# Attention weights from the positive part of the score, one wide VectorE operation per half, and the softmax denominator inverted in columns

## The chip, the cores and the metric

The kernel runs on one core of a Trainium2 chip. The metric is the device time of one execution in microseconds; with several runs the median counts. TensorE (PE) multiplies matrices and writes PSUM banks; VectorE (DVE), ScalarE (ACT) and GpSimd (POOL) work elementwise; each engine runs its own instruction stream, and streams meet only at semaphores.

## The reference, cut to what matters

The program is a small graph network: two graph-attention layers, linear attention, and mixtures of experts. The change touches the attention weights of the two graph-attention layers, and what follows them in the first one (4 heads, 512 features each, 1250 nodes):

```python
h = (x @ W).reshape(N, heads, d_out)
as_n = jnp.einsum('nhd,hd->nh', h, a_src)
ad_n = jnp.einsum('nhd,hd->nh', h, a_dst)
e = jax.nn.leaky_relu(as_n[src] + ad_n[dst], 0.2)
e_max = jax.lax.stop_gradient(jax.ops.segment_max(e, dst, num_segments=N))
ex = jnp.exp(e - e_max[dst])
denom = jax.ops.segment_sum(ex, dst, num_segments=N)
alpha = ex / (denom[dst] + 1e-16)
out = jax.ops.segment_sum(alpha[:, :, None] * h[src], dst, num_segments=N)
h = jax.nn.elu(out + b)        # between layer 1 and layer 2
```

## The kernel before

The graph is held dense: CT[source, destination] is the number of edges. A weight matrix P[source, destination] = count x exp(e - max) is built per head in five **chunks** of 250 destinations (IC), each in two **halves** q of 5 source tiles of 125 (HT), so one half is a 125 x 1250 block of the scratch U.

One half runs through four engines. TensorE first turns two columns of coefficients into rows that lie on all partitions (`coef_rows`, L804), and ScalarE copies them from the bank (L1165, `ab_rows`). Then, per half: ScalarE writes five lines "0.2 x source + row 1" (`lines`, L1172); VectorE takes the maximum with "source + row 0" in five operations of 125 x 250 (`exponents`, L1764); ScalarE takes the exponential of the whole half (`exponential`, L1177); VectorE multiplies by the counts (`counted`, L1771, P_ready). From there ScalarE writes the fp16 high part (`high_part`, L1155), while GpSimd adds the five tiles up for the denominator (`sums`, L1434, P_sums) and subtracts for the low part (L1437, P_low).

For chunk c TensorE computes the denominator in one fp32 product with a matrix of ones (`den1`, 128 x 250: the sum stands on every partition), then four **aggregations** (`agg1`, f = 0 to 3, 30 products of 250 columns each, L610 to L612), then `w2` for chunk c - 1 (48 products of 384 columns, four banks). TensorE's groups take six PSUM banks in turn, in the order of the list `pe_groups`; a group waits until the bank's previous user is released (`freed`). VectorE inverts the denominator (L1828, L1830: 128 x 250), then for each f scales the aggregation (`elu_in`, L1781), forms min(x + b, 0) (L1783), waits for ScalarE's exponential and positive part of it (L1220, L1221), and adds and splits the result into high and low parts (`elu_out`, L1791, L1793, L1795). `w2_rows` (L1805) adds the w2 banks of the chunk before and releases them. Between these, at f = 0 and 2 stands `exponents` and at f = 1 and 3 `counted` for halves that are needed one or two chunks later (LEAD = 3). In the first two chunks of head 0 and in head 3 VectorE also does `neighbours` (L1729, the running minimum).

The order on every engine is the order in which the code is written; nothing is scheduled by a planner.

Of the kernel before, what the change touches and what calls it, by code (L numbers as in the profile page):

```python
# [51 lines left out]
def pe_groups():  # L52
# [27 lines left out]
    for h in range(H1):  # L80
        g += [("h1", h, t) for t in range(T)]
        if h == 0:
            g += [("max1", 0, i) for i in range(3)]
        for c in range(NC):
            g += [("den1", h, c)] + [("agg1", h, c, f) for f in range(FC)]
            if h == 0 and c == 1:
                g += [("max1", h_, i) for h_ in range(1, H1) for i in range(3)]
            if c:
                g += [("w2", h, (c - 1) * TC + t, i) for t in range(TC) for i in range(2)]
        g += [("w2", h, (NC - 1) * TC + t, i) for t in range(TC) for i in range(2)]  # L90
# [51 lines left out]
def build(nc, x, src, dst, W1, a1_src, a1_dst, b1, W2, a2_src, a2_dst, b2, Wqkv, bqkv, Wp, bp, rf,  # L142
          ln_w, w_router, wi, wo, Wg1, bg1, w_qkv, w_proj, in_g, in_b, out_g, out_b, Wg, F1w, F1b, F2w, F2b, out):
    with ExitStack() as ctx:
# [69 lines left out]
        Ac = misc(40, "p (h t) -> p h t", h=4)  # L214
# [378 lines left out]
        def _(pe):  # L593
# [35 lines left out]
            def close(ins):  # L629
                ins.then_inc(filled_sem, 1)  # L630
# [185 lines left out]
            for h in range(H1):
# [217 lines left out]
        def _(act):  # L1034
# [122 lines left out]
            def lines(q):  # L1157
# [41 lines left out]
            for h in range(H1):  # L1199
                for t in range(T) if h else ():  # L1200
                    high(("h1", h, t), Hh[0][0:TP, t, :], lambda b: b[0:TP, :])
                for c in range(NC):
                    u = h * NC + c
                    for f in range(FC):
# [14 lines left out]
                        act.wait_ge(sem("elu_in"), n + 1)  # L1219
                        do(A(elu_m[n % 2][:, :], elu_m[n % 2][:, :], ACT.Exp))  # L1220
# [301 lines left out]
        def _(v):  # L1522
# [210 lines left out]
            def coef_columns(h, key, dcol):  # L1733
# [10 lines left out]
                do(V.tensor_tensor(Ac[0:TP, h, :], AS[0:TP, :, dcol], Mx[0:TP, h, :], ALU.subtract))  # L1744
# [13 lines left out]
            def exponents(q):  # L1758

                u, h0 = q // 2, q % 2 * HT  # L1760
                col = u // NC if u < H1 * NC else 0
                v.wait_ge(sem("lower_lines"), (q + 1) * HT)
                for t in range(h0, h0 + HT):
                    do(V.scalar_tensor_tensor(U[0:TP, t, :], ab_rows[u % 2][0:TP, 0, :], AS[0:TP, t, col:col + 1], U[0:TP, t, :], ALU.add, ALU.max),  # L1764
                       sem("exponents") if t == h0 + HT - 1 else None)

            def counted(q):

                h0, c = q % 2 * HT, q // 2 % NC
                v.wait_ge(sem("exps"), q + 1)  # L1770
# [3 lines left out]
            def elu_in(h, c, f):  # L1774
# [406 lines left out]
```

## Time and profile before

| | us |
|---|---|
| three runs | 2609.99, 2614.15, 2617.36 |
| median | 2614.15 |
| profiled execution | 2611.02 |
| its span, first to last instruction | 2609.3 |

The profiled execution lies 3.1 us under the median. Rows of the profile name an engine, a line of the kernel and a tile; "x5" is a count of instructions merged in one row; a bracket at the end of a row is idle time of that engine before it, and who ended it. The clock column is the granted TensorE clock as a share of full speed.

### The profile page before, as it was taken

Reading aid. Unit: us, or ns where it says so; the run is one execution under the profiler, and the core shown is the slowest. Engines: PE = TensorE matmul, PEld = TensorE weight load, DVE = VectorE, ACT = ScalarE, POOL = GpSimd, SP = SyncE. Lnnn points to the kernel's source line nnn. Section 1 sums busy time; section 2 is a strip of 40 time slices with the busy share of each in tenths; the row PEclk is TensorE's granted clock in tenths of the full one; section 3 lists DMA queues with packets and bytes.
Section 4 is the critical chain, followed back from the end, with each engine's and each line's share of the span. In section 5 each row is a group of like instructions: output and inputs, shape, how many; then the busy total and the mean of one; then the engine's idle time right before and its main releaser. Section 6 shows DMA issues by size and latency. Waiting matters only on the chain.

```text
span 2609.3 us, 37247 instructions
## 1 busy us (share of the span) xinstructions
PE 2047.1 (78%) x13540; PEld 1574.2 (60%) x13540; DVE 1485.0 (57%) x3001; ACT 704.4 (27%) x1389; POOL 763.3 (29%) x719
## 2 busy tenths in 40 slices
PE   3968988899427897887887588499789999793991
PEld 2734645566316775666666476466668888683771
DVE  4586567755798659569479775611286123661101
ACT  2532223201433334244244343200132001320110
POOL 3650002001543435445333253500105130601002
PEclk9989899999668998999998788599699999895996
DMA  6210000111600000100000002267602010005553
GB/s 180 77 49 13 13 13 25 39 69 37 214 6 13 22 10 13 31 7 19 19 13 1 32 28 79 87 234 274 174 1 85 13 49 1 1 9 184 183 194 135
DMA packets 98788, 172.73 MB, mean 66 GB/s; under 512 B 20177, under 2 KB 62577, under 8 KB 98635
## 3 DMA queue, kind: packets, MB, share of 16 engines
q1 hardware_dynamic: 83675, 131.88, 15.3%
q0 software_dynamic: 12800, 32.85, 4.3%
q10 hardware_dynamic: 2160, 5.90, 0.6%
q8 instruction: 104, 1.70, 0.3%
q14 instruction: 49, 0.40, 0.1%
HBM read 134.61 MB, written 37.38 MB: 66 GB/s over the span
## 4 chain that ended last, share of the span: by engine, by line
PE 55%; DVE 27%; ACT 5%; issue 5%; DMA 2%; SPq 2%; POOL 2%; DVEq 1%; POOLq 0%; ACTq 0%
PE bank L610 12%; PE bank L611 12%; PE bank L612 12%; PE bank L606 12%; DVE WK L1764 5%; PE bank L695 3%; DVE WK L1578 3%; DVE WK L1795 3%; DVE WK L1771 2%; DVE R2t L1729 2%; ACT WK L1172 2%; PE bank L639 1%; DVE R1t L1791 1%; DVE WK L1793 1%; DVE WK L1830 1%
## 5 line engine op out<-in xcount | busy, mean ns | idle before, releaser
L610 PE MATMUL bank<-WK 125*128 125x250 f16 x800 | 230.1, 288 | 77.6 <-DVE R1t L1781 31.6
L1434 POOL TENSOR_TENSOR WK<-WK 125x250 f32<-125x250 f32 x225 | 175.1, 778 | 356.6 <-DVE WK L1771 342.9
L611 PE MATMUL bank<-WK 125*128 125x250 f16 x800 | 228.5, 286 | 0.0
L612 PE MATMUL bank<-WK 125*128 125x250 f16 x800 | 227.7, 285 | 0.0
L1764 DVE SCALAR_TENSOR_TENSOR WK<-MISC,WK 125x250 f32<-125x250 f32 x250 | 171.9, 752 | 51.8 <-ACT WK L1172 51.8
L1659 DVE TENSOR_SCALAR CTt<-CTt 125x125 f16 x416 | 125.4, 301 | 56.7 <-issue 36.2
L1437 POOL TENSOR_TENSOR WK<-WK 125x1250 f16<-125x1250 f32 x50 | 135.0, 2700 | 70.8 <-ACT WK L1155 70.8
L1660 DVE TENSOR_SCALAR R1t<-CTt,MISC 125x500 f16 x416 | 151.6, 365 | 0.0
L610 PE MATMUL bank<-CTt,RTt 128*125 128x384 f16 x360 | 120.2, 334 | 31.1 <-DVE RTt L1576 29.5
L610 PEld LDWEIGHTS bank<-WK 125*128 125x128 f16 x800 | 82.0, 102 | 98.0 <-issue 45.3
L1042 ACT ACTIVATE WK<-bank 125x512 f16<-125x512 f32 (+2 forms) x172 | 86.6, 572 | 177.3 <-PE bank L612 162.6
L695 PE MATMUL bank<-R1t,CTt 125*125 x416 | 106.4, 394 | 33.0 <-DVE R1t L1660 24.3
L610 PE MATMUL bank<-CTt,WK 128*125 128x384 f16 x320 | 107.3, 335 | 16.2 <-DVE WK L1795 16.2
L611 PE MATMUL bank<-CTt,RTt 128*125 128x384 f16 x360 | 119.3, 331 | 0.0
L612 PE MATMUL bank<-CTt,RTt 128*125 128x384 f16 x360 | 119.2, 331 | 0.0
L1400 POOL CAST WK<-WK 128x768 f16<-128x768 f32 x18 | 16.2, 897 | 332.9 <-PE bank L612 331.1
L610 PE MATMUL bank<-R2t,WK 125*128 125x64 f16 (+1 forms) x440 | 94.4, 266 | 16.5 <-DVE WK L1578 14.1
L611 PE MATMUL bank<-CTt,WK 128*125 128x384 f16 x320 | 107.2, 335 | 0.0
L612 PE MATMUL bank<-CTt,WK 128*125 128x384 f16 x320 | 106.9, 334 | 0.0
L606 PE MATMUL bank<-WK 128*128 128x64 f32 (+2 forms) x530 | 99.5, 349 | 9.4 <-ACT WK L1249 4.8
L1972 DVE COPY WK<-bank 64x384 f32<-64x384 f32 x32 | 17.6, 550 | 156.1 <-PE bank L606 156.1
L695 PEld LDWEIGHTS bank<-R1t,CTt 125*125 x416 | 57.2, 138 | 79.5 <-issue 57.7
(363 smaller groups left out, 5689.0 us busy)
## 6 DMA issues: line engine op xcount, KB each, us to landing
CTt<-in_L_ffn_W_dram POOLq DMA_DIRECT2D x16, 1152.0 KB, 9.9
WK<-in_L_ffn_wi_dram SPq DMA_DIRECT2D x11, 1152.0 KB, 5.8
WK<-in_L_ffn_wo_dram SPq DMA_DIRECT2D x11, 1152.0 KB, 8.7
WK<-scr_in SPq DMA_DIRECT2D x24, 384.0 KB, 3.2
R1t<-in_L_gnn_W_dram SPq DMA_DIRECT2D x64, 128.0 KB, 2.2
WK<-in_L_mix_W_qkv_dram SPq DMA_DIRECT2D x18, 384.0 KB, 3.5
scr_in<-CTt SPq DMA_DIRECT2D x1, 6912.0 KB, 29.6
WK<-in_L_mix_w_qkv_dram SPq DMA_DIRECT2D x18, 384.0 KB, 3.2
```

What stands on the lines that cost most here:

```text
L606: return nc.tensor.matmul(o, lhsT, rhs, start=first, stop=last)
L610: nc.tensor.matmul(o, lhsT[0], rhs[0], start=first, stop=False)
L611: nc.tensor.matmul(o, lhsT[0], rhs[1], start=False, stop=False)
L612: return nc.tensor.matmul(o, lhsT[1], rhs[0], start=False, stop=last)
L695: ins = nc.tensor.matmul(ps[0:TP, 0:500], lo_ring[0:TP, bass.ds(slot * 252 + 126 * q, TP)], key_ring[0:TP, bass.ds(slot * 1000 + 500 * q, ...
L1042: do(A(o, view(bank(*key)), func, **kw), sem("high_made"))
L1434: do(g.tensor_tensor(S, U[0:TP, 0, :] if t == 1 else S, U[0:TP, t, :], ALU.add), sem("P_sums") if t == t0 + HT - 1 else None)
L1437: do(g.tensor_tensor(Pm[u % 2][1][0:TP, part, :], U[0:TP, part, :], Pm[u % 2][0][0:TP, part, :], ALU.subtract), sem("P_low"))
L1578: do(V.scalar_tensor_tensor(o, b, scalar, hi, op, ALU.subtract), freed(*key))
L1659: V.tensor_scalar(lo_ring[0:TP, bass.ds(slot * 252 + 126 * q, TP)], iota16[0:TP, 0:TP], lo_cols[0:TP, bass.ds(g + NG * q, 1)], None, ALU.i ...
L1660: ins = V.tensor_scalar(key_ring[0:TP, bass.ds(slot * 1000 + 500 * q, 500)], iota16[0:TP, 0:500], key_cols[0:TP, bass.ds(g + NG * q, 1)], ...
L1764: do(V.scalar_tensor_tensor(U[0:TP, t, :], ab_rows[u % 2][0:TP, 0, :], AS[0:TP, t, col:col + 1], U[0:TP, t, :], ALU.add, ALU.max), sem("ex ...
```

## The change

The score is written another way: leaky_relu(s + d) - max = 0.8 x relu(s + d) + 0.2 x s + (0.2 x d - max).

* `lines` on ScalarE becomes five Relu operations of "row 0 + source", row 0 being the plain destination coefficient (so the tile `Ac` goes).
* `exponents` on VectorE becomes one operation of 125 x 1250: 0.8 x U + row 1, with row 1 repeated over the five tiles.
* `exponential` on ScalarE becomes five operations of 125 x 250, with 0.2 x s as their bias; `counted` waits for all five.
* `den1` becomes two fp32 products that leave the sums as two columns of 125; VectorE inverts 125 x 2 numbers (`rd2`); a new group `rden1`, two fp32 products after aggregation f = 0, spreads them over the partitions, and VectorE copies that bank to `rden`. TensorE waits for `den_inverse` before it.
* `elu_in` loses its second operation (L1783); ScalarE takes exp(z + b) and relu(z + b) directly; `elu_out` applies min(.., 1) and the -1 in its three operations.

```diff
-            g += [("den1", h, c)] + [("agg1", h, c, f) for f in range(FC)]
+            g += [("den1", h, c), ("agg1", h, c, 0), ("rden1", h, c)] + [("agg1", h, c, f) for f in range(1, FC)]
...
-                    close(mm(ps[:, 0:IC], ones[0:TP, :], Sp[u % 2][0:TP, :], True, True))
+                    for t in range(TC):
+                        ins = mm(ps[0:TP, t:t + 1], Sp[u % 2][0:TP, t * TP:(t + 1) * TP], ones[0:TP, 0:1], True, True)
+                    close(ins)
...
+                        if f == 0:
+                            pe.wait_ge(sem("den_inverse"), u + 1)
+                            ps = group("rden1", h, c)
+                            for t in range(TC):
+                                ins = mm(ps[:, t * TP:(t + 1) * TP], rd2[0:TP, t:t + 1].to_broadcast([TP, 128]), ident[0:TP, 0:TP], True, True)
+                            close(ins)
...
-                    do(A(U[0:TP, t, :], ab_rows[u % 2][0:TP, 1, :], ACT.Identity, bias=AS2[0:TP, t, col:col + 1]), sem("lower_lines"))
+                    do(A(U[0:TP, t, :], ab_rows[u % 2][0:TP, 0, :], ACT.Relu, bias=AS[0:TP, t, col:col + 1]), sem("upper_parts"))
...
-                do(A(U[0:TP, h0:h0 + HT, :], U[0:TP, h0:h0 + HT, :], ACT.Exp), sem("exps"))
+                for t in range(h0, h0 + HT):
+                    do(A(U[0:TP, t, :], U[0:TP, t, :], ACT.Exp, bias=AS2[0:TP, t, col:col + 1]), sem("exps"))
...
-                v.wait_ge(sem("lower_lines"), (q + 1) * HT)
-                for t in range(h0, h0 + HT):
-                    do(V.scalar_tensor_tensor(U[0:TP, t, :], ab_rows[u % 2][0:TP, 0, :], AS[0:TP, t, col:col + 1], U[0:TP, t, :], ALU.add, ALU.max),
-                       sem("exponents") if t == h0 + HT - 1 else None)
+                v.wait_ge(sem("upper_parts"), (q + 1) * HT)
+                part = U[0:TP, h0:h0 + HT, :]
+                do(V.scalar_tensor_tensor(part, part, 0.8, ab_rows[u % 2][0:TP, 1, :].unsqueeze(1).to_broadcast([TP, HT, IC]), ALU.mult, ALU.add), sem("exponents"))
...
-                do.settle()
-                do(V.tensor_scalar(elu_m[n % 2][:, :], elu_z[n % 2][:, :], b1c[:, h * FC + f:h * FC + f + 1], 0.0, ALU.add, ALU.min), sem("elu_in"))
...
-                    do(V.tensor_scalar(rden[:, :], bank("den1", h, c)[:, 0:IC], 1e-16, None, ALU.add), freed("den1", h, c))
+                    do(V.tensor_scalar(rd2[0:TP, :], bank("den1", h, c)[0:TP, 0:TC], 1e-16, None, ALU.add), freed("den1", h, c))
                     do.settle()
-                    do(V.reciprocal(rden[:, :], rden[:, :]))
+                    do(V.reciprocal(rd2[0:TP, :], rd2[0:TP, :]), sem("den_inverse"))
+                    filled(v, "rden1", h, c)
+                    do(V.tensor_copy(rden[:, :], bank("rden1", h, c)[:, 0:IC]), freed("rden1", h, c))
```

VectorE at the start of chunk 3 of head 1, before (lines of the kernel before):

```order
1148 L1828 TENSOR_SCALAR WK<-bank 128x250
1149 L1830 RECIPROCAL WK<-WK 128x250
1150 L1781 TENSOR_TENSOR R1t<-bank,WK 128x250
1151 L1783 TENSOR_SCALAR R1t<-R1t,MISC 128x250
1152 L1764 SCALAR_TENSOR_TENSOR WK<-MISC,WK 125x250 x5
1153 L1781 TENSOR_TENSOR R1t<-bank,WK 128x250
1154 L1783 TENSOR_SCALAR R1t<-R1t,MISC 128x250
1155 L1771 SCALAR_TENSOR_TENSOR WK<-WK,CTt 125x1250
1156 L1791 SCALAR_TENSOR_TENSOR R1t<-R1t 128x250
```

The same place in a chunk of the changed kernel (its own line numbers; L1774 is the wide operation, L1839 the copy of the spread denominator):

```order
1192 L1835 TENSOR_SCALAR MISC<-bank 125x2
1193 L1837 RECIPROCAL MISC<-MISC 125x2
1194 L1839 COPY WK<-bank 128x250
1195 L1790 TENSOR_TENSOR R1t<-bank,WK 128x250
1196 L1774 SCALAR_TENSOR_TENSOR WK<-WK,MISC 125x1250
1197 L1790 TENSOR_TENSOR R1t<-bank,WK 128x250
1198 L1780 SCALAR_TENSOR_TENSOR WK<-WK,CTt 125x1250
1199 L1798 SCALAR_TENSOR_TENSOR R1t<-R1t 128x250
```

Between the reciprocal and the first scaling there is now a copy that needs TensorE; five operations became one, and the operation after each scaling is gone.

TensorE in chunk 3 of head 1, before: the end of w2, the coefficient rows, the denominator, and the first products of the aggregations, which run on without a break for 120 products:

```order
4537 L612 MATMUL bank<-CTt,WK 125x384
4538 L606 MATMUL bank<-MISC 125x125 x4
4539 L606 MATMUL bank<-WK,MISC 128x250
4540 L610 MATMUL bank<-WK 128x250
4541 L611 MATMUL bank<-WK 128x250
```

After, the same chunk; the rows left out are the 30 products of aggregation f = 0:

```order
4545 L611 MATMUL bank<-CTt,WK 125x384
4546 L605 MATMUL bank<-MISC 125x125 x4
4547 L605 MATMUL bank<-MISC,WK 125x1 x2
4548 L609 MATMUL bank<-WK 128x250
...
4577 L611 MATMUL bank<-WK 128x250
4578 L605 MATMUL bank<-MISC 128x125 x2
4579 L609 MATMUL bank<-WK 128x250
```

The new pair in row 4578 stands between f = 0 and f = 1 and waits for VectorE's reciprocal, so f = 1 to 3 stand behind that wait.

## Rows read from the trace of the kernel before

**Rows 1.** The page: busy time by engine
```profile
PE 2047.1 (78%) x13540; PEld 1574.2 (60%) x13540; DVE 1485.0 (57%) x3001; ACT 704.4 (27%) x1389; POOL 763.3 (29%) x719
```

**Rows 2.** Stretches: length, busy us (count) PE, PEld, DVE, ACT, POOL, clock, DMA
```profile
718.50:795.98 77.48, 15.71 (x122) 12.82 (x122) 76.17 (x86) 31.60 (x51) 40.17 (x34) 0.59 0.04 10
1316.72:1480.40 163.68, 121.31 (x864) 99.51 (x862) 149.30 (x223) 74.97 (x119) 57.51 (x49) 0.86 0.01 2
1511.00:1600.00 89.00, 88.14 (x544) 74.21 (x544) 62.69 (x105) 37.73 (x63) 44.11 (x44) 0.98 0.02 6
```

**Rows 3.** VectorE in time, chunk 3 of head 1: start, length, operation
```profile
1026.98 0.41 DVE L1828 TENSOR_SCALAR WK<-bank 128x250 f32<-128x250 f32 x1
1027.42 1.72 DVE L1830 RECIPROCAL WK<-WK 128x250 f32<-128x250 f32 x1
1029.17 0.42 DVE L1781 TENSOR_TENSOR R1t<-bank,WK 128x250 f32<-128x250 f32 x1
1029.63 0.35 DVE L1783 TENSOR_SCALAR R1t<-R1t,MISC 128x250 f32<-128x250 f32 x1
1029.89 2.03 DVE L1764 SCALAR_TENSOR_TENSOR WK<-MISC,WK 125x250 f32<-125x250 f32 x5
...
1033.24 1.46 DVE L1771 SCALAR_TENSOR_TENSOR WK<-WK,CTt 125x1250 f32<-125x1250 f32 x1 [0.60 <-ACT WK L1177]
...
1038.60 5.03 DVE L1764 SCALAR_TENSOR_TENSOR WK<-MISC,WK 125x250 f32<-125x250 f32 x5 [1.17 <-ACT WK L1172]
...
1046.47 1.46 DVE L1771 SCALAR_TENSOR_TENSOR WK<-WK,CTt 125x1250 f32<-125x1250 f32 x1
...
1051.23 2.65 DVE L1795 TENSOR_TENSOR WK<-R1t,WK 128x250 f16<-128x250 f32 x1
1053.80 1.94 DVE L1805 TENSOR_TENSOR R2t<-R2t,bank 125x384 f32<-125x384 f32 x4
```

**Rows 4.** ScalarE in the same chunk
```profile
1036.48 2.08 ACT L1172 ACTIVATE WK<-MISC 125x250 f32<-125x250 f32 x5
...
1043.66 1.25 ACT L1177 ACTIVATE WK<-WK 125x1250 f32<-125x1250 f32 x1 [4.41 <-DVE WK L1764]
```

**Rows 5.** GpSimd in the same chunk
```profile
1034.78 3.92 POOL L1434 TENSOR_TENSOR WK<-WK 125x250 f32<-125x250 f32 x5 [9.85 <-DVE WK L1771]
1038.66 2.83 POOL L1437 TENSOR_TENSOR WK<-WK 125x1250 f16<-125x1250 f32 x1
```

**Rows 6.** TensorE in time, first aggregation product after an idle time
```profile
996.95 0.28 PE L610 MATMUL bank<-WK 125*128 125x250 f16 x1 [3.12 <-DVE R2t L1805]
1025.72 0.39 PE L610 MATMUL bank<-WK 125*128 125x250 f16 x1 [4.80 <-DVE R2t L1805]
```

**Rows 7.** TensorE alone in stretches: busy us (count), granted clock
```profile
1037.32:1045.12 7.80, 7.80 (x50) 1.00 0.07 19
1029.70:1033.50 3.80, 3.80 (x37) 0.99 0.00 0
1054.40:1060.50 6.10, 6.10 (x30) 0.50 0.00 0
```

**Rows 8.** TensorE, the four fp32 products of the coefficient rows (8 records)
```profile
1014.42 1.03 PE L606 MATMUL bank<-MISC 125*125 125x125 f32 x8
```

**Rows 9.** VectorE, denominator in columns as layer 2 inverts it
```profile
1515.30 0.16 DVE L1868 TENSOR_SCALAR MISC<-bank 125x2 f32<-125x2 f32 x1
1515.49 0.17 DVE L1870 RECIPROCAL MISC<-MISC 125x2 f32<-125x2 f32 x1
```

**Rows 10.** VectorE, last chunk of head 3: its start, and the next w2 sums
```profile
1444.83 0.42 DVE L1828 TENSOR_SCALAR WK<-bank 128x250 f32<-128x250 f32 x1
...
1457.62 1.01 DVE L1805 TENSOR_TENSOR R2t<-R2t,bank 125x384 f32<-125x384 f32 x2
```

**Rows 11.** VectorE, head 0 chunk 0, under a long GpSimd operation
```profile
737.88 2.07 DVE L1783 TENSOR_SCALAR R1t<-R1t,MISC 128x250 f32<-128x250 f32 x1
739.87 3.27 DVE L1764 SCALAR_TENSOR_TENSOR WK<-MISC,WK 125x250 f32<-125x250 f32 x5
```

More of the change, by code:

```diff
@@ L213, in build @@
         Mx = misc(40, "p (h t) -> p h t", h=4)
-        Ac = misc(40, "p (h t) -> p h t", h=4)
         Bc = misc(40, "p (h t) -> p h t", h=4)
@@ L808, in coef_rows @@
                 ps = PS[6 + u % 2]
-                for a, col in enumerate((Ac, Bc)):
+                for a in range(2):
                     for t in range(TC):
                         tt = c * TC + t
-                        ins = mm(ps[0:TP, (a * TC + t) * TP:(a * TC + t + 1) * TP], col[0:TP, h, tt:tt + 1].to_broadcast([TP, TP]),
+                        col = Bc[0:TP, h, tt:tt + 1] if a else AS[0:TP, tt, 4 + h:5 + h]
+                        ins = mm(ps[0:TP, (a * TC + t) * TP:(a * TC + t + 1) * TP], col.to_broadcast([TP, TP]),
                                  ident[0:TP, 0:TP], True, True)
@@ L1176, in exponential @@
                 act.wait_ge(sem("exponents"), q + 1)
-                do(A(U[0:TP, h0:h0 + HT, :], U[0:TP, h0:h0 + HT, :], ACT.Exp), sem("exps"))
+                u = q // 2
+                col = u // NC if u < H1 * NC else 0
+                for t in range(h0, h0 + HT):
+                    do(A(U[0:TP, t, :], U[0:TP, t, :], ACT.Exp, bias=AS2[0:TP, t, col:col + 1]), sem("exps"))
             def h2_high(t):
@@ L1218, in _ @@
                         n = u * FC + f
-                        act.wait_ge(sem("elu_in"), n + 1)
-                        do(A(elu_m[n % 2][:, :], elu_m[n % 2][:, :], ACT.Exp))
+                        emptied(act, "agg1", h, c, f)
+                        do(A(elu_m[n % 2][:, :], elu_z[n % 2][:, :], ACT.Exp, bias=b1c[:, h * FC + f:h * FC + f + 1]))
                         do(A(elu_z[n % 2][:, :], elu_z[n % 2][:, :], ACT.Relu, bias=b1c[:, h * FC + f:h * FC + f + 1]), sem("elu_parts"))
@@ L1743, in coef_columns @@
                 do.settle()
-                do(V.tensor_tensor(Ac[0:TP, h, :], AS[0:TP, :, dcol], Mx[0:TP, h, :], ALU.subtract))
                 return do(V.tensor_tensor(Bc[0:TP, h, :], AS2[0:TP, :, dcol], Mx[0:TP, h, :], ALU.subtract))
@@ L1760, in exponents @@
                 u, h0 = q // 2, q % 2 * HT
-                col = u // NC if u < H1 * NC else 0
-                v.wait_ge(sem("lower_lines"), (q + 1) * HT)
-                for t in range(h0, h0 + HT):
-                    do(V.scalar_tensor_tensor(U[0:TP, t, :], ab_rows[u % 2][0:TP, 0, :], AS[0:TP, t, col:col + 1], U[0:TP, t, :], ALU.add, ALU.max),
-                       sem("exponents") if t == h0 + HT - 1 else None)
+                v.wait_ge(sem("upper_parts"), (q + 1) * HT)
+                part = U[0:TP, h0:h0 + HT, :]
+                do(V.scalar_tensor_tensor(part, part, 0.8, ab_rows[u % 2][0:TP, 1, :].unsqueeze(1).to_broadcast([TP, HT, IC]), ALU.mult, ALU.add), sem("exponents"))
             def counted(q):
                 h0, c = q % 2 * HT, q // 2 % NC
-                v.wait_ge(sem("exps"), q + 1)
+                v.wait_ge(sem("exps"), (q + 1) * HT)
                 do(V.scalar_tensor_tensor(U[0:TP, h0:h0 + HT, :], U[0:TP, h0:h0 + HT, :], 1.0, CT[0:TP, h0:h0 + HT, c * IC:(c + 1) * IC],
@@ L1790, in elu_out @@
                 v.wait_ge(sem("elu_parts"), n + 1)
-                do(V.scalar_tensor_tensor(z, elu_m[n % 2][:, :], -1.0, z, ALU.add, ALU.add))
+                do(V.scalar_tensor_tensor(z, elu_m[n % 2][:, :], 1.0, z, ALU.min, ALU.add))
                 do.settle()
-                do(V.tensor_copy(H1T[u % 2][0][:, f, :], z))
+                do(V.tensor_scalar(H1T[u % 2][0][:, f, :], z, -1.0, None, ALU.add))
                 do.settle()
-                do(V.tensor_tensor(H1T[u % 2][1][:, f, :], z, H1T[u % 2][0][:, f, :], ALU.subtract), sem("elu_done"))
+                do(V.scalar_tensor_tensor(H1T[u % 2][1][:, f, :], z, -1.0, H1T[u % 2][0][:, f, :], ALU.add, ALU.subtract), sem("elu_done"))
             def w2_rows(h, c):
```

## The prediction

> **What bounds the kernel now.** I read the page first: TensorE is busy 78% of the span and VectorE 57% [rows 1], an average over stages with different limits. So I cut the span into stretches. In the first two chunks of head 0 VectorE is busy 76.2 of 77.5 us and TensorE 15.7; in head 3 VectorE 149.3 of 163.7; in layer 2 TensorE 88.1 of 89.0 [rows 2]. The change lives in the first two kinds of stretch, where VectorE leads, and in the third, where it does not. Then I read one chunk instruction by instruction on VectorE, ScalarE, GpSimd and TensorE [rows 3 to 6]. Chunk 3 of head 1 starts with L1828 at 1026.98 and ends when L1805 has run, at 1053.80 + 1.9 = 1055.7: 28.7 us. VectorE has only two idle times in it of any size, 0.60 us before the first L1771 and 1.17 us before the second group of L1764, both for ScalarE. TensorE meanwhile stood 4.80 us before it could start aggregation f = 1, for a bank that VectorE had not released [rows 6]. So VectorE, with short trips to ScalarE, sets the chunk.
>
> A second thing is to be seen: the same five operations L1764 take 2.03 us at 1029.89 and 5.03 us at 1038.60 [rows 3]. At 1038.66 GpSimd began L1437, which ran 2.83 us [rows 5]. An L1783 next to such an operation took 2.07 instead of 0.35 us [rows 3, 11], and L1795 at 1051.23 took 2.65. VectorE is held while a long GpSimd operation runs.
>
> **The chunk after, step by step.** I count from the chunk's start (1026.98 = 0) and take each duration from a row.
>
> Denominator. Before, L1828 and L1830 take 2.19 us until L1781. Now two operations of 125 x 2 take 0.16 + 0.17 [rows 9], about 0.4 with the step between. TensorE then does two fp32 products; four of them take 1.03 [rows 8], so 0.5, plus a signal each way: filled at about 1.15 (bounds 0.9 and 1.6). The copy from the bank is priced as L1828, 0.41. First scaling at 1.6 instead of 2.19. The new pair of column products for the sums costs TensorE what the wide one did, within 0.5 us, and TensorE has idle time there.
>
> First half. The scaling takes 0.45, L1783 (0.38 with its step) is gone, and the wide operation is priced as L1771, which has its shape: 1.46, next start after 1.4. A stride-0 second operand is not in the trace; its bounds are 1.4 and five separate operations, 1.95. It ends at 3.45 instead of 4.87. Five exponentials of 125 x 250 are not in the trace on this tile; I take five L1172, 2.08 [rows 4], against 1.25 before; the lower bound is that 1.25. So `counted` could start at 5.7 instead of 6.26: of the 1.4 us won, ScalarE takes 0.85 back.
>
> But the second scaling stands ahead of `counted` and needs aggregation f = 1. Before, TensorE started it at 1025.72, 1.3 us before the chunk began; now it stands behind the reciprocal and starts at about +1.0, 2.3 us later. At full clock 30 products take 3.1 us (37 in 3.80), at the low level 6.1 [rows 7]. It ends at 4.1 or at 7.3. TensorE had a clock of 0.50 after its idle time before 1054.40, and its product at 1025.72 is the slow kind (0.39), yet after an idle time of 3.12 us before 996.95 it was fast (0.28) [rows 6, 7]. The idle time in front of the new pair would be: chunk 26.6, minus TensorE's own work at full clock, 0.5 + 3 x 3.1 + 7.8 (w2, rows 7) + 1.4 (rows 8 and the denominator) + 3.1 = 22.1, so some 4 us, between these two. So `counted` starts at 5.7 if the clock stays up, 7.9 if the whole of f = 1 runs low; I take the middle, 6.85.
>
> Second half. From `counted` to the second group of exponents ScalarE does what it did: 5.36 us later (1033.24 to 1038.60). There L1437 has just begun or is about to. Before, the group ended 10.3 after `counted`. Now one operation waits once, until L1437 ends, and needs 1.4 itself: 2.9 + 1.4, minus 0.35 since GpSimd is no longer held by an L1783 before: 9.1. Then until the second `counted`: 2.9 before (1038.60 + 5.0 to 1046.47), 2.6 now, with the five exponentials (2.1) under it. From there to the chunk's end the operations are of the same kinds, 9.2 us.
>
> Sum: 5.7, 6.85 or 7.9, + 9.1 + 2.6 + 9.2 = 26.6, 27.75 or 28.8 against 28.7: -2.1, -0.9 or +0.1 us a chunk.
>
> **The sum over the kernel.** Twelve chunks are of this kind (3 and 4 of head 0, 1 to 4 of heads 1 and 2, 1 and 2 of head 3): -25, -11 or +1. In chunks 0 and 1 of head 0 the aggregations are far ahead and nothing waits for TensorE: 0.6 for the denominator, 3 x 0.38, 0.6 for the first wide operation, and of the 5.2 us of L1783 and L1764 [rows 11] 3.1 stay (the hold and 1.4): -4.4 each, -8.8. In the four chunks after a cold start (chunk 2 of head 0, chunk 0 of the others) TensorE computes f = 0 after the denominator, so the new pair comes on top (+1.0), less 1.4 later: -1.6 together. Chunk 3 of head 3 has one half only: 0. The last chunk of head 3 has no half at all, and before all its aggregations were ready: the next w2 sums came 12.8 us after its start [rows 10]. Now f = 1 to 3 and half of w2 follow the reciprocal: 1.0 + 9.3 + 3.9 = 14.2 and the signal, 14.9, or 18 with a low clock: +2.1 to +5.1, I take +3.5. In layer 2 each half's chain is 0.25 longer (-0.6 + 0.85), twice before TensorE starts: +0.5; behind that TensorE leads and the edits are hidden under its 88 us [rows 2]. The first halves of layer 1 cost about nothing by the same terms. Middle: -11 - 8.8 - 1.6 + 3.5 + 0.5 = -17.4. On the profiled execution's 2611.0 that is 2593.6; the median of the runs lies 3.1 above it, so I forecast 2597 for the median.
>
> **A rule weighed.** The rows show the hold of 2.83 us and who suffers it [rows 3, 5]; my sum has VectorE start second at +5.36, as now, as now. By the Trainium skill (page "SBUF — State Buffer", section "SBUF: two separate sides") the pair of ports that VectorE and GpSimd share is an exclusive lock: whichever instruction starts first has it to its end, and the other blocks. The rows fit that. If the wide operation starts first (0.06 us decide today), it ends at +6.8, L1437 runs from there to +9.5, and L1791 behind is held to that: 0.4 to 0.5 later than in my sum, 12 x 0.5 = 6, so -11: 2603. The hold moves, it does not vanish.
>
> **The rivals.**
> * *The clock stays up*: -25 instead of -11 and +2.1 at the end, -33: 2581. For it: busy TensorE has 1.00 and 0.99 in its dense stretches [rows 7]; the idle time is shorter than 4.80. Against: it may be longer than the 3.12 that was harmless.
> * *VectorE starts first*: 2603, above.
> * *The late f = 1 eats the gain*: every chunk has the low level through f = 1, as at 1054.40: +1 - 8.8 - 1.6 + 5.1 + 0.5 = -4: 2610. For it: two of the three starts shown are slow ones.
> * *Slower: TensorE's own round becomes the longest.* Place: f = 1 to 3 behind the reciprocal. If all three run at the low level, TensorE's 22.1 becomes 31.3 a chunk, 2.6 over today's: +31 - 8.8 - 1.6 + 5.1 + 0.5 = +26: 2640. It decides from a chunk of 29.7 on, that is, low clock through most of f = 3. Against: at 1029.70, 4 us after its restart, the clock was back at 0.99 [rows 7].
>
> **How the numbers follow.** A measurement of this kernel tells about 0.3% (7.8 us) from no change. Chances: my forecast 0.42, clock up 0.20, VectorE first 0.09, late f = 1 0.19, TensorE's round 0.10. The first three are faster by over 0.3%: 0.71; the fourth is within: 0.19; the last slower: 0.10. The range runs from just under the clock-up case to somewhat above the late-f = 1 case, 2578 to 2616; the stride-0 bound (0.55 x 2 a chunk at most, +13) lies inside it from my forecast.
>
> **What would show it.** Right: about 40 wide operations in layer 1 near 1.4 us when free and near 4 when L1437 runs; chunk starts (the 125 x 2 TENSOR_SCALAR) 27 to 28.5 us apart in heads 1 and 2, and 4 us closer than before in head 0's first two; a copy from the bank about 1.2 us after the chunk's start; TensorE idle 3 to 4 us before the new pair. Wrong: VectorE idle before the second scaling beyond 3 us in every chunk; a wide operation that takes over 1.6 us free; ScalarE's five exponentials over 2.3; head 3 longer than 163.7 by more than 5.

## The result, and the profile after

| | median us (lowest to highest) | profiled execution | span |
|---|---|---|---|
| kernel before, 4 runs | 2612.61 (2609.99 to 2617.36) | 2611.02 | 2609.3 |
| changed kernel, 4 runs | 2573.92 (2570.17 to 2575.44) | 2570.17 | 2568.4 |

The ratio is 0.9851, interval 0.9833 to 0.9868: 38.7 us faster. The forecast was 2597 with a range from 2578 to 2616, so the direction was right and the gain was more than twice the 17.4 of the sum.

The page of the changed kernel, busy time by engine (busy us, share of the span, instructions), beside [rows 1]:

```profile
PE 2046.2 (80%) x13660; PEld 1583.7 (62%) x13660; DVE 1374.1 (53%) x2736; ACT 753.7 (29%) x1589; POOL 792.5 (31%) x719
```

TensorE's sum is what it was (2047.1 before); VectorE has lost 111 us of 1485, ScalarE has gained 49 and GpSimd 29. Part of VectorE's "busy" time is waiting inside an instruction, so the count of instructions would not have told this. Chunk 3 of head 1 on VectorE, the same place as [rows 3] (start, length, operation, idle time before it; L1774 is the wide operation, L1780 `counted`, L1790 the scaling, L1798 to L1802 `elu_out`, L1812 `w2_rows`):

```profile
1001.27 0.15 DVE L1835 TENSOR_SCALAR MISC<-bank 125x2 f32<-125x2 f32 x1
1001.45 0.17 DVE L1837 RECIPROCAL MISC<-MISC 125x2 f32<-125x2 f32 x1
1002.42 0.42 DVE L1839 COPY WK<-bank 128x250 f32<-128x250 f32 x1 [0.80 <-PE bank L605]
1002.87 0.42 DVE L1790 TENSOR_TENSOR R1t<-bank,WK 128x250 f32<-128x250 f32 x1
1003.21 1.45 DVE L1774 SCALAR_TENSOR_TENSOR WK<-WK,MISC 125x1250 f32<-125x1250 f32 x1
1007.36 0.42 DVE L1790 TENSOR_TENSOR R1t<-bank,WK 128x250 f32<-128x250 f32 x1 [2.70 <-PE bank L611]
1007.70 1.45 DVE L1780 SCALAR_TENSOR_TENSOR WK<-WK,CTt 125x1250 f32<-125x1250 f32 x1
...
1013.05 3.80 DVE L1774 SCALAR_TENSOR_TENSOR WK<-WK,MISC 125x1250 f32<-125x1250 f32 x1 [1.57 <-ACT WK L1181]
1016.77 0.61 DVE L1798 SCALAR_TENSOR_TENSOR R1t<-R1t 128x250 f32<-128x250 f32 x1
...
1019.00 1.46 DVE L1780 SCALAR_TENSOR_TENSOR WK<-WK,CTt 125x1250 f32<-125x1250 f32 x1
...
1023.94 0.79 DVE L1802 SCALAR_TENSOR_TENSOR WK<-R1t,WK 128x250 f16<-128x250 f32 x1
1024.66 1.94 DVE L1812 TENSOR_TENSOR R2t<-R2t,bank 125x384 f32<-125x384 f32 x4
1026.52 0.14 DVE L1835 TENSOR_SCALAR MISC<-bank 125x2 f32<-125x2 f32 x1
```

The chunk takes 25.25 us instead of 28.7. The row to look at is 1023.94: the last operation of `elu_out` takes 0.79 us, where [rows 3] have 2.65. In the kernel before, GpSimd's second sums and second low part stood here (its L1795 began at 1051.23, 0.22 us behind the low part):

```profile
1048.07 2.98 POOL L1434 TENSOR_TENSOR WK<-WK 125x250 f32<-125x250 f32 x4 [2.63 <-DVE WK L1771]
1051.01 2.59 POOL L1437 TENSOR_TENSOR WK<-WK 125x1250 f16<-125x1250 f32 x1
```

GpSimd in the changed kernel's chunk, the rows that answer to [rows 5] and the second half behind them (L1446 `sums`, L1449 the low part, L1412 and L1414 three pieces of the next head's weights that GpSimd splits between the halves):

```profile
1009.23 3.79 POOL L1446 TENSOR_TENSOR WK<-WK 125x250 f32<-125x250 f32 x5 [7.32 <-DVE WK L1780]
1012.97 2.56 POOL L1449 TENSOR_TENSOR WK<-WK 125x1250 f16<-125x1250 f32 x1
1015.48 1.63 POOL L1412 CAST R1t<-R1t 128x256 f16<-128x256 f32 x1
...
1019.06 1.65 POOL L1412 CAST R1t<-WK 128x256 f16<-128x256 f32 x1
...
1021.48 2.98 POOL L1446 TENSOR_TENSOR WK<-WK 125x250 f32<-125x250 f32 x4
1024.42 2.73 POOL L1449 TENSOR_TENSOR WK<-WK 125x1250 f16<-125x1250 f32 x1
```

The second counting ends at 1020.46, but the second sums start only at 1021.48, since two of the pieces' casts took 1.63 and 1.65 us. So the second low part starts at 1024.42, 0.5 us after VectorE has begun its last L1802. It lies under L1812 instead, which reads a PSUM bank and takes its usual 1.94 us. TensorE at the start of the same chunk, beside [rows 6]: the new pair after its idle time, and then single products of f = 1.

```profile
1001.67 0.71 PE L605 MATMUL bank<-MISC 125*128 125x125 f32 x4 [2.22 <-DVE MISC L1837]
1002.22 0.27 PE L609 MATMUL bank<-WK 125*128 125x250 f16 x1
...
1002.97 0.41 PE L609 MATMUL bank<-WK 125*128 125x250 f16 x1
...
1006.23 0.27 PE L610 MATMUL bank<-WK 125*128 125x250 f16 x1
```

The products go from 0.27 to 0.41 us and back, and the granted clock from 1002 to 1005 is 0.62: part of f = 1 ran at the low level. Last, the last chunk of head 3 on VectorE, beside [rows 10]:

```profile
1397.04 0.16 DVE L1835 TENSOR_SCALAR MISC<-bank 125x2 f32<-125x2 f32 x1
...
1403.71 0.42 DVE L1790 TENSOR_TENSOR R1t<-bank,WK 128x250 f32<-128x250 f32 x1 [4.14 <-PE bank L611]
...
1413.69 1.01 DVE L1812 TENSOR_TENSOR R2t<-R2t,bank 125x384 f32<-125x384 f32 x2
```

Its next w2 sums come 16.65 us after its start, against 12.8.

Where the 43 us lie that the changed kernel is ahead when layer 2 starts, from the starts of the 20 chunks in both traces (forecast in brackets): before the first chunk -2.9 (0); chunks 0 and 1 of head 0 -7.7 (-8.8); the four chunks after a cold start -8.7 (-1.6); the twelve chunks -29.4 (-11); chunk 3 of head 3 +0.9 (0); from the last chunk to layer 2 +4.6 (+3.5). From there to the end of the span +2.3 (+0.5).

### The profile page after: what moved, and what is told of

The parts are those of the page before. It is cut to its first block, busy times and chain, and to the rows that moved or that the text cites. A ratio compares the mean times of both kernels' runs of the same rounds, so it can differ in the third digit from the quotient of the medians.

```text
span 2568.4 us, 37442 instructions
## 1 busy us (share of the span) xinstructions
PE 2046.2 (80%) x13660; PEld 1583.7 (62%) x13660; DVE 1374.1 (53%) x2736; ACT 753.7 (29%) x1589; POOL 792.5 (31%) x719
## 4 chain that ended last, share of the span: by engine, by line
PE 58%; DVE 23%; ACT 6%; issue 5%; DMA 3%; SPq 2%; POOL 2%; DVEq 1%; POOLq 0%; ACTq 0%
PE bank L609 13%; PE bank L605 13%; PE bank L610 13%; PE bank L611 13%; PE bank L694 3%; DVE WK L1774 3%; DVE WK L1590 3%; DVE WK L1780 2%; DVE R2t L1741 2%; DVE R1t L1798 2%; DVE WK L1802 2%; ACT WK L1181 2%; PE bank L638 1%; ACT WK L1189 1%; DVE WK L1800 1%
## 5 line engine op out<-in xcount | busy, mean ns | idle before, releaser
L1446 POOL TENSOR_TENSOR WK<-WK 125x250 f32<-125x250 f32 x225 | 173.6, 771 | 294.0 <-DVE WK L1780 280.3
L609 PE MATMUL bank<-WK 125*128 125x250 f16 x800 | 227.8, 285 | 12.0 <-issue 12.0
L610 PE MATMUL bank<-WK 125*128 125x250 f16 x800 | 226.2, 283 | 0.0
L611 PE MATMUL bank<-WK 125*128 125x250 f16 x800 | 225.5, 282 | 0.0
L1449 POOL TENSOR_TENSOR WK<-WK 125x1250 f16<-125x1250 f32 x50 | 143.1, 2862 | 70.2 <-ACT WK L1164 70.2
L1774 DVE SCALAR_TENSOR_TENSOR WK<-WK,MISC 125x1250 f32<-125x1250 f32 x50 | 118.7, 2374 | 57.3 <-ACT WK L1181 57.3
L694 PE MATMUL bank<-R1t,CTt 125*125 x416 | 105.9, 393 | 32.6 <-DVE R1t L1672 24.4
L1189 ACT ACTIVATE WK<-WK,MISC 125x250 f32<-125x250 f32 x250 | 104.0, 491 | 88.6 <-DVE WK L1774 88.6
L605 PE MATMUL bank<-MISC 125*125 125x125 f32 (+1 forms) x280 | 49.2, 326 | 95.1 <-DVE MISC L1837 87.3
L1412 POOL CAST WK<-WK 128x768 f16<-128x768 f32 x18 | 16.3, 906 | 332.2 <-PE bank L611 330.6
L609 PE MATMUL bank<-CTt,WK 128*125 128x384 f16 x320 | 104.0, 325 | 4.5 <-DVE WK L1802 4.5
L605 PEld LDWEIGHTS bank<-MISC 125*125 125x125 f32 (+1 forms) x280 | 43.2, 230 | 101.8 <-DVE MISC L1837 91.7
L1181 ACT ACTIVATE WK<-MISC 125x250 f32<-125x250 f32 x250 | 103.6, 490 | 0.8
## 6 DMA issues: line engine op xcount, KB each, us to landing
scr_in<-CTt SPq DMA_DIRECT2D x1, 6912.0 KB, 29.4
```

What stands on the lines that cost most here:

```text
L605: return nc.tensor.matmul(o, lhsT, rhs, start=first, stop=last)
L609: nc.tensor.matmul(o, lhsT[0], rhs[0], start=first, stop=False)
L610: nc.tensor.matmul(o, lhsT[0], rhs[1], start=False, stop=False)
L611: return nc.tensor.matmul(o, lhsT[1], rhs[0], start=False, stop=last)
L694: ins = nc.tensor.matmul(ps[0:TP, 0:500], lo_ring[0:TP, bass.ds(slot * 252 + 126 * q, TP)], key_ring[0:TP, bass.ds(slot * 1000 + 500 * q, ...
L1181: do(A(U[0:TP, t, :], ab_rows[u % 2][0:TP, 0, :], ACT.Relu, bias=AS[0:TP, t, col:col + 1]), sem("upper_parts"))
```

## The experiments

Each kernel ran 4 to 12 times beside the kernel before. "Chunk" is the mean distance of the starts of chunks 1 to 4 of head 1 (for e8 and e10, which move the inversion, of the copies of the spread denominator, by which the changed kernel has 24.9 and not 25.1); "held tails" counts the last operations of `elu_out` of at least 2.6 us in layer 1 (the others: 0.4 to 1.0, a few 1.8). Both columns come from one execution of each kernel; that of e4 took 2593.8, 10 us over its median, those of e2, e5 and e9 took 6 to 8 us less than theirs.

| | median us | ratio to before, interval | chunk us | held tails |
|---|---|---|---|---|
| before | 2610.83 to 2612.61 | 1 | 28.7 | 16 |
| changed kernel | 2573.92 | 0.9851, 0.9833 to 0.9868 | 25.1 | 5 |
| e1 wide only | 2606.90 | 0.9990, 0.9979 to 1.0001 | 28.3 | 16 |
| e2 elu only | 2593.17 | 0.9927, 0.9912 to 0.9942 | 27.9 | 14 |
| e3 both, no columns | 2568.32 | 0.9838, 0.9824 to 0.9852 | 25.1 | 5 |
| e4 pieces moved | 2583.73 | 0.9891, 0.9874 to 0.9907 | 26.9 | 15 |
| e5 e3 + short low part | 2525.99 | 0.9674, 0.9657 to 0.9691 | 23.3 | 0 |
| e6 before + short low part | 2578.04 | 0.9874, 0.9855 to 0.9893 | 26.4 | 0 |
| e7 five narrow | 2622.71 | 1.0049, 1.0030 to 1.0068 | 28.9 | 14 |
| e8 early inverse | 2558.86 | 0.9804, 0.9786 to 0.9823 | 23.7 | 5 |
| e9 changed + short low part | 2530.81 | 0.9690, 0.9676 to 0.9704 | 22.9 | 0 |
| e10 e9 + early inverse | 2517.01 | 0.9635, 0.9614 to 0.9656 | 22.3 | 0 |
| e11 e2 + short low part | 2553.59 | 0.9774, 0.9750 to 0.9798 | 25.1 | 0 |
| e12 e1 + short low part | 2552.93 | 0.9780, 0.9756 to 0.9804 | 24.8 | 0 |

My theory after the result: the gain beyond the sum is the hold at the chunk's end. Rivals: another part of the change is worth more than I gave it, or the denominator in columns saves VectorE more than it costs.

**The parts alone.** e1 is the kernel before with the three edits of the score (`lines`, `exponents`, `exponential`) and nothing else; e2 has only the missing operation:

```diff
-                do.settle()
-                do(V.tensor_scalar(elu_m[n % 2][:, :], elu_z[n % 2][:, :], b1c[:, h * FC + f:h * FC + f + 1], 0.0, ALU.add, ALU.min), sem("elu_in"))
```

> The kernel before with the score rewritten alone: five Relu, one wide VectorE operation, five exponentials with a bias. Denominator and the function behind the aggregation are as before. Theory A (the chain of counted, ScalarE's lines, exponents, ScalarE's exponentials sets the chunk; each half wins one hold's remainder and loses 0.85 us on ScalarE): about 1 us a chunk in heads 1 and 2 and 2 to 2.5 in the first two chunks, so 2590 to 2600. Rival B (the narrow operations were the cost themselves, five holds or five fixed parts each): 2 x 2 us a chunk, so 2565 to 2575, all of the gain.

> The kernel before with the second operation behind each scaling (L1783) taken out and its work given to ScalarE and to the three operations of elu_out; the score and the denominator as before. It takes 4 x 0.38 us of VectorE's time from each of 20 chunks. Theory A: two of the four stand under ScalarE's part of the chain (before the first and the second counted), so some 0.8 a chunk, 2595 to 2600. Rival B' (VectorE's busy time is the measure): 20 x 1.5 = 30, so 2582.

> The changed kernel with the denominator as it was (one wide fp32 product, a 128 x 250 reciprocal of 1.72 us on VectorE, no second product, no wait of TensorE for VectorE). Theory A (the columns give VectorE back 0.6 us but put aggregation f = 1 behind the reciprocal, where the second scaling waits 1 to 2.7 us for it): no slower than the changed kernel, chunks of 25 us in heads 1 and 2, the last chunk of head 3 near 13 us instead of 16.6, total 2565 to 2575. Rival C (the columns carry a large part of the gain, since 1.72 us of VectorE are gone from 20 chunks): 2595 to 2608.

e1 gained nothing that can be told from no change, less than either of its ranges; e2 gained about 18 us, between its two forecasts and nearer the first; both together (e3) about 42, as expected. So the two are worth some 20 us more together than apart, and the columns are not where the gain is: e3 without them stands at 0.9838, inside the changed kernel's interval. The trace of e1, chunk 3 of head 1, VectorE and then GpSimd (here L1767 is the wide operation, L1797 the last of `elu_out`, L1441 the low part):

```profile
1032.42 1.46 DVE L1767 SCALAR_TENSOR_TENSOR WK<-WK,MISC 125x1250 f32<-125x1250 f32 x1 [1.18 <-ACT WK L1173]
1033.80 2.78 DVE L1793 SCALAR_TENSOR_TENSOR R1t<-R1t 128x250 f32<-128x250 f32 x1
...
1044.38 2.65 DVE L1797 TENSOR_TENSOR WK<-R1t,WK 128x250 f16<-128x250 f32 x1
```

```profile
1032.48 3.82 POOL L1441 TENSOR_TENSOR WK<-WK 125x1250 f16<-125x1250 f32 x1
...
1044.16 2.59 POOL L1441 TENSOR_TENSOR WK<-WK 125x1250 f16<-125x1250 f32 x1
```

The wide operation began 0.06 us ahead of GpSimd's and took 1.46; GpSimd's took 3.82 instead of 2.6, and the next VectorE operation 2.78 instead of 0.41. Whichever starts first runs, the other waits for its end. At the chunk's end GpSimd is ahead by 0.22 us (1044.16 against 1044.38), and L1797 is held. In e2 the same, VectorE first:

```profile
1028.50 5.43 DVE L1764 SCALAR_TENSOR_TENSOR WK<-MISC,WK 125x250 f32<-125x250 f32 x5 [1.56 <-ACT WK L1172]
...
1040.73 2.65 DVE L1793 SCALAR_TENSOR_TENSOR WK<-R1t,WK 128x250 f16<-128x250 f32 x1
```

```profile
1037.55 2.99 POOL L1434 TENSOR_TENSOR WK<-WK 125x250 f32<-125x250 f32 x4 [2.57 <-DVE WK L1771]
1040.51 2.59 POOL L1437 TENSOR_TENSOR WK<-WK 125x1250 f16<-125x1250 f32 x1
```

GpSimd had 2.57 us of idle time before the second sums, and is again ahead by 0.22 us. In the changed kernel, with both edits, it is 0.5 us behind (1024.42 against 1023.94 above). The race at the chunk's end is decided by about half a microsecond, and neither edit alone turns it.

**The pieces moved.** Seen from VectorE's chunk, GpSimd has two sums of a half and a low part behind each, and the three weight pieces between the two. In e4 the pieces stand ahead of the first sums instead, where GpSimd has idle time (7.32 us above), so that the second sums can start at once; all else is the changed kernel:

```diff
                 sums(2 * u)
+                if u % NC and h + 1 < H1:
+                    split_pieces(("W1h", h + 1), most=3)
                 sums(2 * u + 1)
...
-                elif h + 1 < H1:
-                    split_pieces(("W1h", h + 1), most=3)
```

> The changed kernel; on GpSimd the three weight pieces of a chunk stand before the chunk's second half of sums instead of behind it, so that the sums of the half counted last in a chunk start at once. Theory A (in heads 1 and 2 the pieces delay these sums, and the long GpSimd subtraction then falls under w2_rows, which reads a bank and is not held; this is the 1.7 us a chunk that my forecast lacked): the hold of some 2.6 us is back under the last L1802 of the chunk, chunks of heads 1 and 2 go from 25 to 26.5 or more, the kernel to 2582 to 2592. Rival D (the end of the chunk became short because ScalarE and TensorE are better placed): no change, 2570 to 2578.

The trace of e4, chunk 3 of head 1, VectorE and GpSimd:

```profile
1034.30 2.65 DVE L1804 SCALAR_TENSOR_TENSOR WK<-R1t,WK 128x250 f16<-128x250 f32 x1
```

```profile
1031.13 2.99 POOL L1446 TENSOR_TENSOR WK<-WK 125x250 f32<-125x250 f32 x4 [5.07 <-DVE WK L1782]
1034.08 2.60 POOL L1449 TENSOR_TENSOR WK<-WK 125x1250 f16<-125x1250 f32 x1
```

With the sums on time the hold is back, in 15 places, and 10 us of the time with it: 2583.7 against 2573.9, intervals apart. In chunk 3 of head 1 the move changes nothing else on VectorE: e4 has 6.42 us to the first `counted`, 9.09 from there to the end of the wide operation, 2.23 to the second `counted` and 9.21 to the chunk's end, where the changed kernel has 6.43, 9.07, 2.23 and 7.52. Over all of layer 1's chunks the two traces lie 17.5 us apart, about what ten more holds of 1.7 us make; e4's trace is of its slowest execution, so its ten holds are worth somewhere from 10 to 17.5 us.

**The width.** e7 is the changed kernel with `exponents` in five operations again:

```diff
-                do(V.scalar_tensor_tensor(part, part, 0.8, ab_rows[u % 2][0:TP, 1, :].unsqueeze(1).to_broadcast([TP, HT, IC]), ALU.mult, ALU.add), sem("exponents"))
+                for t in range(h0, h0 + HT):
+                    do(V.scalar_tensor_tensor(U[0:TP, t, :], U[0:TP, t, :], 0.8, ab_rows[u % 2][0:TP, 1, :], ALU.mult, ALU.add), sem("exponents") if t == h0 + HT - 1 else None)
```

> The changed kernel with the wide operation written as five operations of 125x250 (0.8 x U + row 1 each). If the gain needs both the shorter middle (wide) and the missing operation after the scaling: the first half is 0.55 us later, the second group ends 1.0 to 1.2 us later, the second counting with it, and the hold at the chunk's end comes back in part; 2585 to 2600, near the kernel that has only the missing operation (2593). Rival (width is worth only its own fixed costs, 24 x 0.55): 2575 to 2587 with the hold at the chunk's end still gone.

Both ranges missed: 2622.7, 49 us over the changed kernel and slower than before. Its rows of chunk 3 of head 1, VectorE and GpSimd:

```profile
1038.21 5.44 DVE L1774 SCALAR_TENSOR_TENSOR WK<-WK,MISC 125x250 f32<-125x250 f32 x5 [1.56 <-ACT WK L1181]
...
1050.57 2.65 DVE L1802 SCALAR_TENSOR_TENSOR WK<-R1t,WK 128x250 f16<-128x250 f32 x1
```

```profile
1040.64 0.59 POOL L1412 CAST R1t<-R1t 128x256 f16<-128x256 f32 x1
...
1047.39 2.99 POOL L1446 TENSOR_TENSOR WK<-WK 125x250 f32<-125x250 f32 x4 [2.69 <-DVE WK L1780]
1050.35 2.59 POOL L1449 TENSOR_TENSOR WK<-WK 125x1250 f16<-125x1250 f32 x1
```

Free, the five take 1.73 us, only 0.28 more than the wide one. Held, they take 5.44 against 3.80: the first, which waits for the low part, takes 2.77, and the four others 0.60, 0.88, 0.60 and 0.88 instead of the 0.41 that each takes when free. So each of these meets one of GpSimd's pieces, whose casts then run in 0.59. The wide operation waits once and then holds the pieces up, which makes GpSimd late for the tail. 1.64 us in the group and 1.69 from the second `counted` to the chunk's end (9.21 against 7.52) make up the 3.2 us by which the changed kernel's chunk is shorter (28.47 against 25.25). Both expectations had left out what the pieces do to five operations in a row. So, with the missing operation in place, this kernel's gain hangs on the width. Without it the score as a whole gains nothing that can be told (e1); there the wide operation stands against what five exponentials cost, and the width by itself was not tried.

**The length of the hold.** e6 and e5 cut GpSimd's low part into five operations, in the kernel before and in e3:

```diff
-                part = slice(t0, t0 + HT)
-                do(g.tensor_tensor(Pm[u % 2][1][0:TP, part, :], U[0:TP, part, :], Pm[u % 2][0][0:TP, part, :], ALU.subtract), sem("P_low"))
+                for t in range(t0, t0 + HT):
+                    do(g.tensor_tensor(Pm[u % 2][1][0:TP, t, :], U[0:TP, t, :], Pm[u % 2][0][0:TP, t, :], ALU.subtract), sem("P_low") if t == t0 + HT - 1 else None)
```

> The kernel before with only GpSimd's low-part subtraction cut into five operations of 125x250. Hold theory: the second group of exponents falls from 5.03 to about 2.6 to 3.2 us and the last operation of a chunk from 2.65 to about 0.9; a chunk loses 2 to 3.5 us in heads 1 and 2: 2565 to 2585. Rival (same total however it is cut): 2605 to 2615. If the low part ends later because GpSimd is now held instead, TensorE starts the next aggregation later, which gives some of it back.

> The changed kernel without the denominator in columns, and GpSimd's low-part subtraction as five operations of 125x250 in place of one of 125x1250. Hold theory (a VectorE operation on SBUF operands that meets a running GpSimd operation waits for all of it): no wait is then longer than about 0.6 us, so the second wide operation falls from 3.80 to about 2.0 us and the last operation of head 3's chunks from 2.65 to about 0.9; 12 chunks x 1.2 to 1.8 plus the tails of head 3: 2540 to 2556. Rival (shared work of the two engines slows both by the same total however it is cut): 2564 to 2574, with the five pieces stretched from 0.55 to 0.8 us or more.

e6: no held tail, 33 us, inside the first theory's range. e5: 2526, below it. The trace of e5, chunk 3 of head 1, VectorE, GpSimd, and the chunk's busy times (us, then PE, PEld, DVE, ACT, POOL, clock, DMA):

```profile
994.72 1.90 DVE L1767 SCALAR_TENSOR_TENSOR WK<-WK,MISC 125x1250 f32<-125x1250 f32 x1 [1.56 <-ACT WK L1173]
```

```profile
994.63 4.76 POOL L1441 TENSOR_TENSOR WK<-WK 125x250 f16<-125x250 f32 x5
```

```profile
983.00:1006.60 23.60, 23.27 (x191) 20.21 (x190) 19.80 (x28) 14.54 (x31) 20.73 (x28) 1.00 0.08 22
```

The wide operation takes 1.90 instead of 3.80, GpSimd's five 4.76 instead of 2.56 for one: now it is mostly GpSimd that is held, and the chunk is the shorter for it. TensorE is busy 23.27 of 23.60 us at a granted clock of 1.00, where the changed kernel has 0.93 over the chunk:

```profile
1001.20:1026.80 25.60, 24.27 (x184) 20.69 (x184) 20.08 (x30) 14.66 (x31) 17.49 (x18) 0.93 0.06 16
```

TensorE's idle time in this chunk is down to 0.33 us, and no stretch at the low level is left in it; that was not in my expectation and is the likely reason that e5 came out below it.

If the long hold alone made the two edits worth more together than apart, they must add up once it is short. e11 is e2, and e12 is e1, with the short low part.

> The kernel before with the short low parts (2578 us by themselves) and the missing operation after the scaling, nothing else. If the gain of wide and missing operation together was larger than the sum of both alone only because of the long holds, then with short ones the parts add up: together they gave 52 us (2578 to 2526), so this one gives 20 to 30: 2548 to 2558. Rival (they need each other for another reason): 2565 to 2575.

> The kernel before with the short low parts and the score from the positive part (five Relu, one wide VectorE operation per half, five exponentials), nothing else. If the parts add up with short holds: the second group of exponents falls from 4.16 to about 1.9 us, ScalarE's five exponentials take 0.85 back twice, so 1.2 to 2 us a chunk: 2545 to 2558. Rival (they need each other for another reason than the long holds): 2568 to 2578.

From 2578.0 the missing operation gives 24.4, the score 25.1, and both (e5) 52.0. The parts add up within 3 us; with the long low part they had given 17.7, 3.9 and 42.5.

**The columns.** e8 is the changed kernel with VectorE's two 125 x 2 operations for chunk c + 1 standing ahead of `w2_rows` (chunks 2 to 4 of each head), e9 the changed kernel with the short low part, e10 both:

```diff
+                    if 0 < c < NC - 1:
+                        inverse(c + 1)
                     if c:
                         w2_rows(h, c - 1)
```

> The changed kernel with VectorE's inversion of the denominator columns of the next chunk moved ahead of the chunk's last sums (w2_rows), so TensorE gets it before the chunk starts. If the 5 us that the columns cost lie in the wait of aggregations f = 1 to 3 for the reciprocal: the copy's wait of 0.80 us and the 2.70 us before the second scaling both shrink, 2564 to 2570. Rival (the denominator of the next chunk is not there yet at that point, so VectorE waits there and its last sums and the banks they release come later): 2576 to 2590.

> The changed kernel, denominator columns included, with GpSimd's low part as five operations of 125x250. Without the columns this ran in 2526 us, with chunks of 23.6 us of which TensorE was busy 23.3 and never idle. Theory: TensorE now leads, so what the columns take from it (aggregations f = 1 to 3 stand behind the reciprocal, 2.2 us of idle time a chunk in the changed kernel) falls on the path: 12 to 16 chunks x 1 to 1.8, 2538 to 2552. Rival (the columns cost what they cost with the long holds, some 5 us): 2528 to 2534.

> As the kernel beside it, and the inversion of the next chunk's columns stands ahead of the chunk's last sums, so TensorE gets the reciprocal about 2 us earlier. Theory: TensorE's idle time ahead of the new pair goes, and what VectorE saves on the wide reciprocal (1.7 us a chunk) no longer matters where TensorE leads: 2515 to 2528, equal to or somewhat under the 2526 of the kernel without columns. Rival (the reciprocal is still late, or VectorE waits for the next denominator): 2535 to 2550.

e8 gained more than expected, 15 us, apart from both the changed kernel and e3. Its rows, TensorE and VectorE, beside the idle times of 2.22 and 2.70 us above:

```profile
999.11 0.68 PE L605 MATMUL bank<-MISC 125*128 125x125 f32 x4 [1.25 <-DVE R2t L1812]
```

```profile
1003.12 0.42 DVE L1790 TENSOR_TENSOR R1t<-bank,WK 128x250 f32<-128x250 f32 x1 [0.61 <-PE bank L611]
```

In head 3 it gives most: there VectorE's w2 sums, `neighbours` and the operations beside them stand between the old and the new place (9.4 us in the changed kernel, from 1387.60 to 1397.04), and from the first scaling of head 3's first chunk to that of its last e8 takes 120.2 us against 126.9. e9 fell on the rival's side: the columns cost some 5 us with short holds as with long ones, too little to be told from nothing (the intervals overlap those of e5 and e3). I had expected idle time of TensorE in its chunks, and in chunk 3 of head 1 there is none (busy 22.75 of 22.75 us). e10 is in its range. TensorE fills its chunk 3 of head 1 (same columns as above):

```profile
984.07:1006.85 22.78, 22.78 (x191) 20.22 (x189) 18.42 (x28) 14.55 (x31) 20.59 (x27) 1.00 0.07 23
```

At 2517.0 e10 is the fastest of all, 3.65% under the kernel before (interval 3.44 to 3.86) and 57 us under the changed kernel. The denominator in columns without the other edits was not tried.

## Why the prediction was wrong

Point by point, for chunk 3 of head 1, forecast and trace: copy of the spread denominator at 1.15, measured 1.15; first scaling at 1.6, measured 1.60; wide operation 1.4 free, measured 1.45, so the repeated row costs nothing; five exponentials 2.08, measured 2.08; first `counted` at 6.85, measured 6.43; end of the held wide operation 9.1 later, measured 9.07; second `counted` 2.6 later, measured 2.23; from there to the end 9.2, measured 7.52. Sum 27.75 against 25.25. The 9.1 agrees so closely by some luck: its own terms (5.36, 2.9 and 1.4, less 0.35) add up to 9.3. Of the signs named beforehand, two missed: the chunks are 25 us apart, not 27 to 28.5, and TensorE stood idle 2.22 us before the new pair in this chunk, not 3 to 4.

**The step that failed** is the last of the chunk: "From there to the chunk's end the operations are of the same kinds, 9.2 us." They were, but the 9.2 held 1.8 us of waiting for the second low part (L1795 with 2.65 us [rows 3]), and I had the second `counted` start 0.9 us earlier in the chunk (18.55 against 19.49; measured 17.73) without asking whether GpSimd's work would move with it. It did not: the casts of two weight pieces, held up behind VectorE's wide operation and `counted`, kept it back. I had written that VectorE is held while a long GpSimd operation runs, and had applied that to one of the chunk's two low parts.

Eleven tails of 16 came free, about 1.8 us each, so up to 20 us by that working; e4, with ten of them held again, lost 10 us in the medians and 17.5 in the traces. The sum was short by 21, and the hold does not account for all of it: e4 is still 27 us faster than the kernel before, 10 more than the 17.4 of the sum, and its last term is the forecast's 9.2. In chunk 3 of head 1 the rest lies in the first `counted` (6.43 for 6.85) and the second (2.23 for 2.6), 0.8 us a chunk. The chunks show the same. The nine from chunk 2 of head 0 to chunk 3 of head 2 whose tail came free are each 2.6 to 4.3 us shorter, where the forecast had 0.4 to 0.9. The four whose tail stayed held (chunk 3 of head 0, chunks 0 to 2 of head 3) are 1.7 us shorter together, where it had 3.1. Chunk 4 of heads 0, 1 and 2, with no held tail before or after, gained 5.9 together against 2.8. That a free tail is what the forecast missed is shown by e4 (hold put back) and e7 (hold back, and 49 lost with the narrow group), and by e1, e2, e11 and e12, where 20 us of interaction is there with the long low part and gone with the short one.

The term of the four cold-start chunks (-1.6, measured -8.7) missed mainly for the same reason, since three of them lost the held tail, some 5.5 of the 7.1 us. The 2.9 us ahead of the first chunk, which I had at nothing, have not been followed further.

**What held.** Chunks 0 and 1 of head 0, -8.8 against -7.7, in part by luck: chunk 0 gave 2.7 of its 4.4 us, and chunk 1 gave 4.9, of which 1.8 is a held tail that came free. The last chunk of head 3: f = 1 to 3 behind the reciprocal, +3.9 against +3.5, with the 4.14 us wait to be seen. The middle case of the clock: low through part of f = 1 only.

**The rivals.** *VectorE starts first* came true in six of the twelve chunks, beside the forecast and not instead of it; the changed kernel's chunk 2 of head 1 shows it:

```profile
987.35 1.46 DVE L1774 SCALAR_TENSOR_TENSOR WK<-WK,MISC 125x1250 f32<-125x1250 f32 x1 [1.56 <-ACT WK L1181]
988.73 2.78 DVE L1798 SCALAR_TENSOR_TENSOR R1t<-R1t 128x250 f32<-128x250 f32 x1
```

From the start of the first `counted` to the end of the second it took 13.1 us there against 12.8 in chunk 3: 0.4 later, as priced. *The clock stays up* and *the late f = 1* each held in part: the wait before the second scaling was 1.04 us in chunk 2 of head 1 and 2.70 in chunk 3. *TensorE's own round* did not decide; its condition, low clock through most of f = 3, never showed: the longest stretch of products at 0.41 us in layer 1 has 23 of them, within f = 1.

The rows above fit the Trainium skill (page "SBUF — State Buffer", section "SBUF: two separate sides"): the shared ports are an exclusive lock for the whole instruction, whichever starts first has it, and operations of VectorE with two SBUF inputs are among those that take part. The traces agree: L1812, with a bank as one input, took 1.94 us under the low part of 2.73 in the changed kernel, and L1802, with two SBUF inputs, took 2.65 under one in e7. By this rule sliding the low part from the one to the other is worth the whole hold to VectorE.

## What to carry to other kernels

When a VectorE operation in the trace is several times as long as its equals, as here 2.65 us beside 0.79, look for a wait inside it; before shifting work on one engine, take every such wait of the stretch, not only the edited one, and ask whether the GpSimd operation behind it moves along. Edits that shift such a meeting don't add up, so a part that gains nothing alone (e1) may be half of a pair's gain (e12). If GpSimd has slack, cutting its long operations into short ones takes most of the wait away, whoever starts first: one edit of two lines gave 33 us by itself and 42 to 43 on top of the change, without and with the columns.

## What the runs showed that I had not expected

* One VectorE operation of 125 x 1250 against five of 125 x 250 is 0.28 us when free (1.45 and 1.73, same form), but 1.64 us when a busy GpSimd stands beside it.
* The lock works both ways: GpSimd's low part took 2.56 us or, when VectorE was first, 3.82; its cast of 0.59 took 1.63 behind a wide operation.
* TensorE's fp16 product of 250 columns took 0.27 us at first behind an idle time of 2.22 us, then 0.41, and 0.27 again within the same aggregation; in the chunks of e5 and e10 shown, with 0.33 us of idle time and none, the granted clock was 1.00.
